# Five in-order step lists of a kernel's second phase replaced by an earlier set

### What does this kernel compute?

```python
x = x + _L0_attn_ref(_layernorm(x), ...)    # gated delta rule
x = x + _L0_xattn_ref(_layernorm(x), ctx_512, ...)
x = x + _L0_ffn_ref(_layernorm(x), ...)     # attention, then top-2 of 8 experts
x = x + _L1_attn_ref(_layernorm(x), ...)    # causal attention, 16 heads
x = x + _L1_xattn_ref(_layernorm(x), ctx_512, itok, ...)  # all 8 ensembles, gated
x = x + _L1_ffn_ref(_layernorm(x), ...)     # top-2 of 8 experts
```

```python
topv, topi = jax.lax.top_k(probs, K)
h = jax.nn.relu(tok @ w1[e].T + b1[e]) @ w2[e].T + b2[e]
moe_out = moe_out + combine[:, e:e + 1] * h
```

### Which lines change?

The lists of the second phase are exchanged for all five engines; the lists of the first phase, the steps, their instructions and their waits stay. Each new list holds every program as often as the old one does, so a step keeps its place within its stream and changes its place among the others. Cut to the ends of the lists:

```diff
     "last": {
         "pe":
-            "110013322103320311123003102121002130231121031000321120221233032011013220101123303120121132300231223133011010022221333310121023223211331000002303011110"
-            "020210332103102102003000213123130222333222232232122333332332232221133222223223230222333333322322233322333222321220222131102222332333222223223232220332"
...
-            "220033333330211301330322232300201122111111331113121333330002223303021100201222000110222122330331001031100022200122002233222203111122212001113322211132"
-            "0130220130002332222002111003000022331111123322311221330000111030011211123303311031120133033311133311233131331311333311113333",
+            "013123120013230113132003101212002113011300223100321102212203330211013221001123303120011213230223213110330100212221333310100212232311233102000303001011"
+            "120213320030112300102000231123221332011231232222222322232223323333332323333222322222232223232333333302323322322222201022222321313321233333232222222032"
...
+            "100033333333222222332223323333111111111111131131333333302300100000100202222222000222000011122201120020333322233332220300022111202200021121112111200021"
+            "1111102222023233000220200333311222102201113333010000033112120122111301133333331111313111333333110003113112111333331133113333",
         "act":
-            "111000133322230131331102030110212210302003231121113002120000111331222220233310010112320022113030332211232300332211330011112233111001223311222113334420"
...
-            "003113333312213321313323211332111002330120130312441030130230123023032130032312130310202102312031202103131313",
+            "041130322131200321130113330010121112200203013321102132031220000113133122202200110311232100211320300332211203022333322131130012123311101220021333121143"
...
+            "133100331313313233121113323231133214102032103103121030312031032023030231032321133010202302112023101203131313",
         "dve":
-            "111133330000112222300132203111120000112222001333311212031311120003122332000232211130123331210366666666660000666613336622223001111626233061123222123333"
...
-            "00213323013211031230321022003210444212013155522014443203201230155513144401355513013444321355513444555444555444555444555",
+            "441051533022113300112200311322100033112230021122001313121200313112102033211210030223210331230003121362266666666666666660630112233300111230230011622233"
...
+            "02331011033232311113332010022020123324024410211055512202304134420103551544343115351351041324435155344455544455544455545",
         "pool":
-            "113322001301322011110000222333231111110002223311100312202333222333200001113199887797888999660008811898189976911801776000222233300037766672262733322263"
-            "336769676876996867897986679798997966868777884444455555444450004455001115544541122240551042252533315550005533442553544355411144442225555555444400045555"
...
-            "4447944555755544449447555555444444555555444444555555444444555555444444555555444444555555",
+            "376495012802311301323020211101103002223233111111000212231031132002230323233220300311110777788889989899896968668099181010111177000227323020300736762623"
+            "276332622233633779666677797886697999688978968879867986444455554444450045554014154512200101411552552325022355454304540035555543335441114424224555555544"
...
+            "4559554474474455555544444455554554444455555544444455554455445555444444555555444544455555",
         "sp":
-            "aaaaaaaaa2223332327766673262366772326bb23311721767663655a7175a1001001a44504015a8848a50a145a510843421035a2081b084b4015480154883051783720483561288465780"
-            "127438086387214545603617203142b5460764025315bb67b5747564ccaaaacaaaaaaa222a62a602601132261a346012505341657a03147a63074512150436702371407326405437205673"
-            "16034427307213756503264547157130266024435172054126501326076994175349517316375947654579999999999999",
+            "64589a02137baaaaaaaab2233262637372626372626372367621137376aa6771515001504a150415aaa04888a81504a4015041532320b51404b88041580154883704185326784015738826"
+            "04237615880413578204632670145731526042601435775646457bbbbcccaaaaaaaaaaaa22a00262626aa1162a332651045126047351405104373762154051370432676240513704730426"
+            "37620473402653711540736237155137042604621537269042651041956240739615473991753193754596759799999999",
```

More of the change, by code:

```diff
@@ L205 @@
         "pe":
-            "110013322103320311123003102121002130231121031000321120221233032011013220101123303120121132300231223133011010022221333310121023223211331000002303011110"
-            "020210332103102102003000213123130222333222232232122333332332232221133222223223230222333333322322233322333222321220222131102222332333222223223232220332"
-            "221323332331003330333311022200222131332222111130122223303333322113233312001113331111322012011331001321211233002131112213133000000001111120000010020110"
@@ L209 @@
[L209 to L216, removed]
@@ L217 @@
-            "110001101220230022203001121212200101110033020113010033033311110010002200033111333003331000111212332111331312211200133301111000221330300002233111003303"
-            "020333311111220003233003110223332303022100033223000002002223323113000302330022100320003313133033220000022232233231133331300333302232000003323001101112"
-            "220033333330211301330322232300201122111111331113121333330002223303021100201222000110222122330331001031100022200122002233222203111122212001113322211132"
-            "0130220130002332222002111003000022331111123322311221330000111030011211123303311031120133033311133311233131331311333311113333",
@@ L221 @@
-        "act":
-            "111000133322230131331102030110212210302003231121113002120000111331222220233310010112320022113030332211232300332211330011112233111001223311222113334420"
[L223 to L227, removed]
-            "003113333312213321313323211332111002330120130312441030130230123023032130032312130310202102312031202103131313",
@@ L229 @@
-        "dve":
-            "111133330000112222300132203111120000112222001333311212031311120003122332000232211130123331210366666666660000666613336622223001111626233061123222123333"
[L231 to L236, removed]
-            "00213323013211031230321022003210444212013155522014443203201230155513144401355513013444321355513444555444555444555444555",
@@ L238 @@
-        "pool":
-            "113322001301322011110000222333231111110002223311100312202333222333200001113199887797888999660008811898189976911801776000222233300037766672262733322263"
-            "336769676876996867897986679798997966868777884444455555444450004455001115544541122240551042252533315550005533442553544355411144442225555555444400045555"
-            "400054533350044555044444052225544544444222555522111554425000411124333114445514443333312223300000011100333522222222111201112112221000033311113333322233"
-            "222222333000111200022200001113333331100013312223111333300086887877899867111333889866689867799777976996696679698868776698998869797696885554444446875554"
-            "4447944555755544449447555555444444555555444444555555444444555555444444555555444444555555",
+            "013123120013230113132003101212002113011300223100321102212203330211013221001123303120011213230223213110330100212221333310100212232311233102000303001011"
@@ new lines @@
+            "120213320030112300102000231123221332011231232222222322232223323333332323333222322222232223232333333302323322322222201022222321313321233333232222222032"
+            "231222233333131003303333330022101122222223323222203333013311232333130111101231113111232102031300111132211123301230223300000000310001111112000010211110"
+            "202003113130000131111112010000000223110000033011111001000100001111000011100000001111111000000000000000010001111111031000100111100133033330133201000300"
+            "220111111132222133330003330002223003331111113123330000001322222222113333223322211101201100000033332111213331130022220022200003323222333223321100111001"
@@ new lines @@
+            "110100033122010333232011111333222000232233300020222011000211100332111333133121211333010321122222200000002222102200000311111133333300001110010222100210"
+            "120023033110213012000111020002000223002200001300030020111001221220022233113202310133002212210101221201102212112211212221233003330331121320322033033233"
+            "223030020333321333121133030020010001100201000332003233112002130301320203012003030131012220212122320022032201032211123123313222113213221222123111331121"
+            "322332111231122113311233301223313012033110221332012201232310321310022212232132100222122103122120103332022010220231113022112223113121013222030100021000"
@@ new lines @@
+            "200230200301312312133123130101121201301133203312002332231331113332322220222000303003033222032330223022233033022021232300102201233310303002210103002130"
+            "030122001301000113311003100113311331110011031013310033133310100033030113313132332323122232222211222221112331322332222222232132222211123233222213122011"
```

(27 more changed lines are left out.)

### Where does the old version spend its time?

One profiled execution on the slowest core, in us unless ns is written; L12 is line 12 of the kernel. 1 busy time (PEld: TensorE's weight loads), 2 busy tenths in 40 slices (PEclk: granted clock), 3 DMA queues, 4 the chain that ended last, 5 costly groups with the idle time before them and its releaser, 6 DMA issues.

```text
span 2222.9 us, 67944 instructions
## 1 busy us (share of the span) xinstructions
PE 1911.7 (86%) x27216; PEld 1571.6 (71%) x27216; DVE 1554.9 (70%) x4301; ACT 1211.9 (55%) x2811; POOL 961.7 (43%) x1176
## 2 busy tenths in 40 slices
PE   6789888989988998899979689787598999899992
PEld 4666676767767776677757478677377888789991
DVE  7488678787878877789757844684588766865332
ACT  6356775577765785557756345243244554344551
POOL 3542336423354234542244454250777422125466
PEclk9999999999999999999999799999599999999996
DMA  4000000000000000000010044577111010006883
GB/s 147 5 6 2 1 2 6 6 1 2 2 6 5 2 2 2 5 5 2 1 39 9 13 115 111 148 191 187 61 30 29 9 46 4 9 16 189 236 227 112
DMA packets 98342, 110.71 MB, mean 50 GB/s; under 512 B 32048, under 2 KB 72496, under 8 KB 97520
## 3 DMA queue, kind: packets, MB, share of 16 engines
q1 hardware_dynamic: 88944, 87.73, 14.1%
q0 software_dynamic: 9088, 18.63, 3.4%
HBM read 89.73 MB, written 16.58 MB: 48 GB/s over the span
## 4 chain that ended last, share of the span: by engine, by line
PE 58%; DVE 18%; ACT 9%; issue 7%; POOL 6%; DMA 2%; SPq 0%; POOLq 0%; DVEq 0%; ACTq 0%
PE PS L2143 6%; PE PS L2122 5%; PE PS L685 4%; PE PS L1592 4%; PE PS L1598 4%; PE PS L1071 3%; POOL GOT L1750 3%; PE PS L1086 2%; PE PS L1047 2%; DVE mx L1065 2%; PE PS L1171 2%; PE PS L1188 2%; PE PS L1060 2%; PE PS L1078 2%; PE PS L1150 2%
## 5 line engine op out<-in xcount | busy, mean ns | idle before, releaser
L2157 ACT ACTIVATE wh<-PS,we 128x128 f32<-128x128 f32 x624 | 173.3, 380 | 198.9 <-PE PS L2122 198.5
L2011 POOL DMA_INDIRECT wx<-x,INV x156 | 153.2, 982 | 150.8 <-PE PS L2134 54.6
L651 POOL TENSOR_TENSOR xrs<-xrs,Cs 128x2 f32<-128x2 f32 x112 | 78.9, 704 | 318.5 <-DVE xrs L643 317.3
L1065 DVE TENSOR_REDUCE mx<-PS 128x8 f32<-128x512 f32 x256 | 175.1, 684 | 57.1 <-PE PS L1047 28.6
L2122 PE MATMUL PS<-wxT,we 128*128 128x128 f32 x1248 | 168.9, 282 | 18.6 <-issue 14.6
L1067 DVE TENSOR_TENSOR P<-PS,mx 128x512 f32<-128x512 f32 x256 | 177.1, 692 | 8.8
L1514 POOL TENSOR_TENSOR km<-qk,Cs 128x1024 f32<-128x1024 f32 x64 | 121.2, 1901 | 129.9 <-ACT qk L1471 56.1
L1071 PE MATMUL PS<-Cs,P 128*128 128x128 f32 x1024 | 156.0, 284 | 18.7 <-ACT P L1229 12.4
L2122 PEld LDWEIGHTS PS<-wxT,we 128*128 128x128 f32 x1248 | 154.7, 196 | 24.0 <-issue 22.4
L1628 ACT ACTIVATE eh<-PS 128x256 f32<-128x256 f32 x256 | 93.6, 383 | 134.1 <-PE PS L1592 132.5
L1592 PE MATMUL PS<-exF,WX 128*128 128x256 f32 x512 | 150.5, 395 | 10.8 <-DVE X L1648 6.4
(11 more groups left out here) (356 smaller groups left out, 5132.0 us busy)
## 6 DMA issues: line engine op xcount, KB each, us to landing
we<-in_wf SPq DMA_DIRECT2D x78, 322.0 KB, 4.2
we<-in_wl SPq DMA_DIRECT2D x78, 322.0 KB, 4.0
yf<-wy SPq DMA_DIRECT2D x78, 64.0 KB
ys<-wy SPq DMA_DIRECT2D x78, 64.0 KB
R<-in_wa SPq DMA_DIRECT2D x1, 3072.0 KB, 15.5
wx<-x,INV POOLq DMA_INDIRECT x156, 3.6
X<-in_x SPq DMA_DIRECT2D x4, 512.0 KB, 15.2
WX<-in_wf SPq DMA_DIRECT2D x1, 2048.0 KB, 7.8
```

The source lines that it names most:

```text
L1065: e.tensor_reduce(A.mx[r], S3, AX, ALU.max).then_inc(*o.inc())
L2011: e.indirect_dma_start(out=WB[s].x[q // NS % NX], out_offset=None, in_=x1[k], in_offset=bass.IndirectOffsetOnAxis(ap=INV[k % NH][:, q - T0 ...
L2157: i = e.activation(B.h[:, 128 * f:128 * f + 128], ps(s, 1)[:, 128 * f:128 * f + 128], ACT.Relu, bias=w[:, 512 + f:513 + f])
```

### How long did it take before?

| | |
|---|---|
| time, median of 3 | 2222.42 us |
| the profiled execution's own time | 2224.8 us |
| its span | 2222.9 us |
| PE busy | 1911.7 us (86%) |
| DVE busy | 1554.9 us (70%) |
| ACT busy | 1211.9 us (55%) |
| POOL busy | 961.7 us (43%) |
| chain that ended last, by engine | PE 58%, DVE 18%, ACT 9%, issue 7%, POOL 6%, DMA 2% |
| mean granted TensorE clock | 0.958 |

### What was expected?

From 1,080 us on, TensorE's 965 busy of 1,143 us were the floor. An eighth of some 130 us of order-dependent idle, 16 us, was added to 2,222 us: 2,238 us, between 2,202 and 2,285.

### What happened to the run time?

The edit cost 0.88% of the run time.

The changed kernel takes 2240.92 us (median of 5 runs, 2239.38 to 2249.38) against 2222.42 us (2219.38 to 2228.83). The ratio is 1.0088, 95% interval 1.0063 to 1.0113. The prediction was 2,238 us.

The account below looks back on a forecast made before the run.

Parts of the forecast that it names:

- Slower by a small amount, 2,238 us: Whole kernel: a small loss of 16 us on 2,222 us; chance of slower by over 0.2% 0.59.
- TensorE's work is the floor and the loss is idle time: From 1,080 us to the end: TensorE busy 965 of 1,143 us, the floor; the sum concerns its 178 us idle.
- The final gathers are fixed: Last 63 us: 44.6 us of TensorE idle follow from GpSimd's final gathers, busy 42 us; either order ends so.
- A loss of many short waits over the whole phase, an eighth of 130 us: From 1,080 us on: ill-fitting step lengths add short waits, an eighth of some 130 us of order-dependent idle, 16 us.
- Little comes from the clock: From 1,080 us on: little return expected from the granted clock; no us given for it in the sum.
- The way to the other side: the stretch from 1,500 to 1,620 us filled better: New lists take half of 40 us idle there, none elsewhere: 2,202 us; chance of faster by over 0.2% 0.29.

### Why the prediction came out right, and where its reasoning didn't

The main cause of the measured loss (1.0088, 18.5 us by trace from the last residual of the layer before to the last tile) is the order of the last layer's expert tiles and of what leads over to them. With all five lists back to their former order from the first of these tiles on, the changed kernel took 2224.44 us against 2219.87, ratio 1.0022 (1.0004 to 1.0041). By the traces the larger part arises in one passage of 40 us, from the layer with the eight ensembles to the last layer's tiles, where 218 TensorE instructions run from 2,020 to 2,060 us against 319. There the new lists put two kinds of steps in the wrong place: on GpSimd a 0.7 us power step behind six more row gathers (1.25 us each with issue), and on VectorE the routing of the last tokens in one bunch ahead of copies that TensorE waits for. A smaller part arises between 2,100 and 2,140 us, with 289 instructions against 330.

Both kinds of misplacement, put into the kernel before, made it 1.0074 (1.0053 to 1.0095) times as long; the power step alone gave 1.0018 (1.0003 to 1.0033), so the bunch, in its company, is worth some 0.56%. That shows that each costs time, the power step little and the bunch more. It doesn't show that the two make the whole loss of the change: the bunch put in was denser than that of the new lists, that kernel ran 312 TensorE instructions from 2,000 to 2,060 us where the changed kernel ran 363 (468 before), and it lost nothing behind. That the totals agree is in part chance.

- **Slower by a small amount, 2,238 us.** Measured 2,240.9. Right in direction and size, the size by luck, as the next steps show. The range went up to 2,285 us with no term behind that end.
- **TensorE's work is the floor and the loss is idle time.** Right only in the sum: from 1,080 us to the end its busy time went from 964.9 to 963.8 us and its idle time from 178 to 195 us, 17 us more where 16 were forecast. The sum hides two terms of opposite sign. Up to 1,980 us TensorE was busy 8.5 us less (773.5 to 764.9 us) and idle 8.5 us more, which cost nothing. After 1,980 us, where the loss was made, it was idle 8.6 us more (51.5 to 60.1) and busy 7.4 us more (191.4 to 198.9) for the same work. So nearly half of the loss is slower work and not idle time.
- **The final gathers are fixed.** Right within 2.4 us: 43.3 us from the last down matmul to the end before, 40.9 after.
- **A loss of many short waits over the whole phase, an eighth of 130 us.** This step failed. The traces stand level at 1,980 us with 25,596 TensorE instructions each, and all former lists from the last layer's tiles on brought the ratio back to 1.0022 (1.0004 to 1.0041). The eighth was a guess that met the right size for another reason; the loss sits in two places of the last layer, and in the larger one in two concrete queue positions.
- **Little comes from the clock.** This step failed too; the sum had the clock at nothing. After a stop of 3.7 us the mean granted clock between 2,020 and 2,040 us was 0.74 against 1.00, and a group of 8 matmuls took 1.91 us where one of the same line before the stop took 1.06; the levels behind these are 1.2 and 2.4 GHz. An estimate from the traces: at the former mean of 0.119 us of busy time for an instruction, the 218 instructions from 2,020 to 2,060 us would have kept TensorE busy for 25.9 us; it was busy for 31.8, which is 5.9 of the 7.4 us above. The Trainium skill, "TensorE: Matmul & The Clock Gate", Part 1, says that the array's clock is gated between these two by how busy the engine has been; the trace agrees, with the slow groups right behind the stop.
- **The way to the other side: the stretch from 1,500 to 1,620 us filled better.** It wasn't: 43.9 us idle there after, 40.6 before.

The smaller loss, between 2,100 and 2,140 us, is seven stops of 0.6 to 0.8 us at a granted clock of 1.00, each for VectorE's copy of rows that had just been transposed. With all five lists of the kernel before in the new order from about 2,055 us on, the same seven stops stood there and 284 TensorE instructions ran against 330; that kernel took 1.0059 (1.0034 to 1.0084), with other stops at the seam in it, so the time doesn't price the seven. TensorE's list alone isn't the cure: taking other streams' steps in between on it, in the changed kernel, removed five of them and gave 1.0098 (1.0075 to 1.0121), no gain. That the other engines' lists set the pace there fits this and isn't shown.

Moving the power step forward in the changed kernel, and nothing else, gave 1.0065 (1.0044 to 1.0087); a gain over 1.0088 isn't shown. Its stop of 3.7 us went, one of 1.6 us came for the next power step, which now stood behind the gathers, and the next two grew from 1.9 and 1.1 to 3.4 and 2.7 us, behind the bunched routing. What stays open: whether both corrections together bring the changed kernel back to all but the smaller loss (run was only the reverse, both faults put into the former lists), what the bunch costs without the late power step, which list makes the smaller loss, and whether the lists ahead of the passage cost the 0.2% that remain with the former lists behind it.

### What carries over to other kernels?

Compare two orders of the same steps by how many instructions each engine has run at one time: the place from which the counts stay apart is the place of the loss (here they had parted by 149 one way and 94 the other before, and met again), and totals of waits hide it. A faulty order put into the good kernel has to match in place as well as in total: here the totals agreed while one of two losses was missing. In fixed lists look first at passages between stages, where a step of under a microsecond that a chain hangs on can stand behind a row of prefetches, and where a one-off serial block (routing here) can stand ahead of copies that feed the busiest engine. Repairing one of two queue positions in a row can hand the wait to the next, as it did here, so price them together.

### What did the runs show of the hardware that was not expected?

A stop of 4 us slows what comes behind it. With only the power step put behind six more gathers, in the kernel before, TensorE stopped 4.08 us, and the mean granted clock from 2,020 to 2,040 us was 0.83 against 1.00; 88 instructions ran there against 148. In that trace, of the slowest of twelve executions, the distance to the last tile grew by 7.2 us. The median time grew by 4.8 us (ratio 1.0018, 1.0003 to 1.0033), so that such a stop costs more than its own length isn't shown by the times. With the routing bunched as well there were three stops of 3 to 4 us within 30 us; the mean granted clock was 0.74 over 40 us, and 161 instructions ran against 319; in the next 40 us it was 1.00. The seven stops of 0.6 to 0.8 us within 23 us left it at 1.00.
